# GpSimd's pauses between the scatters of a graph kernel are taken out

**Trace summary.** How to read it: one execution, slowest core, us unless ns; L and a number is a source line. 1 busy time by engine, 2 the same in 40 slices (tenths; PEclk the granted TensorE clock), 3 DMA queues, 4 the chain that set the end, 5 groups by cost and what they waited for, 6 DMA issues and landing times. The chain is left out here.

```text
span 6894.9 us, 114300 instructions
## 1 busy us (share of the span) xinstructions
PE 5100.2 (74%) x28673; PEld 3413.1 (50%) x28958; DVE 2048.3 (30%) x4409; ACT 1071.2 (16%) x2670; POOL 3249.0 (47%) x3312
## 2 busy tenths in 40 slices
PE   1333467777777878777887787876788869999988
PEld 0222345555544444444444444444444448888876
DVE  7734533333432222322224222222222252000012
ACT  2523400000110000200002000011000032222221
POOL 2887844444455555455554555545555505000014
PEclk9975588888888898889998898988898989999998
DMA  7045144444455555555555555555555532111112
GB/s 260 0 67 155 51 131 132 132 123 135 116 170 152 157 154 151 149 154 161 158 161 148 156 156 154 154 133 170 157 158 152 154 93 73 46 58 58 49 48 90
DMA packets 447911, 874.84 MB, mean 127 GB/s; under 512 B 115730, under 2 KB 261016, under 8 KB 444746
## 3 DMA queue, kind: packets, MB, share of 16 engines
q0 software_dynamic: 184544, 526.38, 27.3%
q10 hardware_dynamic: 97068, 178.12, 8.7%
q1 hardware_dynamic: 166078, 167.82, 7.9%
HBM read 725.48 MB, written 146.57 MB: 126 GB/s over the span
## 5 line engine op out<-in xcount | busy, mean ns | idle before, releaser
L1238 POOL DMA_INDIRECT sets<-rows,index x2480 | 2353.5, 949 | 2038.2 <-issue 704.1
L1930 PE MATMUL bank<-resid,arena 128*128 128x512 bf16 x3920 | 1384.6, 395 | 110.2 <-issue 109.2
L1931 PE MATMUL bank<-sets,arena 128*128 128x256 bf16 x4116 | 1159.8, 282 | 93.1 <-issue 83.6
L1859 PE MATMUL bank<-sets,row_out 128*128 x2348 | 875.2, 408 | 304.8 <-issue 252.3
L1860 PE MATMUL bank<-sets,row_out 128*128 x2432 | 703.2, 289 | 115.5 <-issue 108.1
L1930 PEld LDWEIGHTS bank<-resid,arena 128*128 128x128 bf16 x4116 | 418.1, 102 | 638.5 <-issue 230.4
L2269 PE MATMUL bank<-sets,arena 128*128 128x256 f32 x2480 | 636.0, 390 | 51.6 <-ACT arena L2287 36.1
L453 POOL DMA_INDIRECT dense<-sets x399 | 508.8, 1275 | 223.2 <-issue 106.3
L1560 DVE TENSOR_SCALAR summed<-bank,dinv 128x256 f32<-128x256 f32 x196 | 94.5, 482 | 1618.9 <-remote 1119.2
L1268 ACT ACTIVATE index<-arena x620 | 127.8, 206 | 2869.6 <-issue 1335.2
L1859 PEld LDWEIGHTS bank<-sets,row_out 128*128 x2432 | 246.8, 101 | 626.3 <-issue 413.8
(11 more groups left out here) (400 smaller groups left out, 5658.3 us busy)
## 6 DMA issues: line engine op xcount, KB each, us to landing
arena<-dense ACTq DMA_DIRECT2D x315, 384.0 KB
arena<-dense ACTq DMA_DIRECT2D x105, 416.0 KB
sets<-rows,index POOLq DMA_INDIRECT x2480
dense<-arena SPq DMA_DIRECT2D x21, 1568.0 KB, 20.9
rows<-resid SPq DMA_DIRECT2D x40, 384.0 KB, 2.6
rows<-resid SPq DMA_DIRECT2D x30, 512.0 KB, 3.9
expert_in<-zero SPq DMA_DIRECT2D x14, 1024.0 KB
expert_out<-zero SPq DMA_DIRECT2D x14, 1024.0 KB
```

The lines of the kernel that those rows point to most:

```text
L1238: pool.indirect_dma_start(got0_words[:, j, 0:W0 // 2] if first else got[:, j, :], None, rows0 if first else rows, bass.IndirectOffsetOnAxi ...
L1859: pe.matmul(to[:, 0:2 * D], ones, rows_here[:, a:a + 2 * D], start=start, stop=False)
L1930: pe.matmul(bank[:, 5, 0:2 * D], cells, high_parts[:, s, :], start=t == 0, stop=False)
L1931: mm = pe.matmul(bank[:, 5, D:2 * D], cells, low_parts[:, s, :], start=False, stop=False)
```

**Old kernel.**

- time, median of 3 runs: 6871.82 us (6860.15 to 6875.47)
- profiled execution: its own time, its span: 6896.53 us, 6894.9 us
- TensorE matmul busy: 5100.2 us (74%)
- VectorE busy: 2048.3 us (30%)
- ScalarE busy: 1071.2 us (16%)
- GpSimd busy: 3249.0 us (47%)
- the scatters (L453), 399 of them: 508.8 us busy, mean 1275 ns
- the pauses (L440), 99 of them: 912 to 926 ns each
- first and last start of a scatter: 119.6 us, 839.3 us

**Computes.**

```python
def _mpnn(x, edge_index, edge_attr, mlp_w, mlp_b, ew1, ew2, bn_g, bn_b):
    n = x.shape[0]
    row, col = (edge_index[0], edge_index[1])
    deg = jax.ops.segment_sum(jnp.ones((edge_index.shape[1],), x.dtype), col, num_segments=n)
    dinv = jnp.where(deg > 0, deg ** (-0.5), 0.0)
    norm = dinv[row] * dinv[col]
    h = x
    for l in range(N_LAYERS):
        edge_fea = jnp.concatenate([edge_attr[:, 3:] @ ew1[l], edge_attr[:, 0:3] @ ew2[l]], axis=-1)
        msg = norm[:, None] * (h[row] + edge_fea)
        agg = jax.ops.segment_sum(msg, col, num_segments=n)
        h = jax.nn.relu(jnp.concatenate([h, agg], axis=1) @ mlp_w[l] + mlp_b[l])
...
x = x + _L0_gnn_ref(_layernorm(x, axis=-1), edge_index, edge_attr_4, ...)
x = x + _L0_ffn_ref(_layernorm(x, axis=-1)[None], ...)[0]
```

**Patch.**

`rest`, which fills the scratch tile, is removed with its calls, its tile `idle` and its semaphore `rested`. The scatters, their order and their waits stay.

```diff
-REST_W = 960
-BURST = 4
...
         trash = sb("trash", [P, 1])
-        idle = sb("idle", [P, REST_W])
-        rested = sem("rested")
-        rests = [0]
...
-        def rest(pool):
-
-            rests[0] += 1
-            if rests[0] > 1:
-                pool.wait_ge(rested, rests[0] - 1)
-            pool.memset(idle[:], 0.0).then_inc(rested, 1)
-
         def scatter_round(pool, j):
 
             for i in range(ND):
-                if (j * ND + i) % BURST == BURST - 1:
-                    rest(pool)
                 if i % QT == 0:
```

**Outcome.** Run time went up by 1.9%.

The kernel without the pauses takes 7003.87 us (median of 10 runs, 6956.96 to 7060.59) against 6872.53 us before: a ratio of 1.0189, with a 95% interval of 1.0151 to 1.0227. It is slower by 1.9%. The profile after is of an execution of 7070.99 us, the slowest and one that counts as a slow run, with a span of 7069.3 us; so the two profiled spans lie 174.4 us apart and the medians 131.3 us.

The account below looks back on a forecast made before the run. It took GpSimd's scatters to set the time of the three stages. Gains of 14, 15.5 and near 25 us, together 54.5 us off 6872.53, gave a forecast of 6817 us, with a range from 6798 to 6846 us.

Parts of the forecast that it names:

- GpSimd sets the end of each stage: All three stages: each waits for its scatters; TensorE stands 97.4 and 79.8 us before the second and third stage.
- a pause costs 0.78 us where nothing else holds the scatters back: Free scatters: pause 0.91 us, next scatter starts after 0.17 us in place of 0.30; 0.78 us a pause.
- the gain of 54.5 us: Three stages together: 14, 15.5 and near 25 us; nothing later takes it back, since the layers wait for the last scatter.
- 25 us were to be won: Third stage: 47 pauses, at most 37 us; VectorE hides some, leaving some 30, and other work caps the gain near 25.
- 15.5 were to be won in the second: Second stage: 21 pauses, nearly all free, so 15.5 us gained.
- pauses are hidden while VectorE is busy throughout: First stage, 158 to 284 us: pitch 3.07 us, with a pause 3.09, so taking pauses out gives nothing.
- the first stage's forecast: First stage: free tail of about 97 us holds 16 of 31 pauses, 12.5 us; a little from its start makes 14.
- The other side that was named: Some 250 free scatters wait for DMA queue room, 1.55 us over 1.46: 22 us more, 6894 us; slower by over 0.2%: 0.06.

**Why the prediction was wrong.**

- **That GpSimd sets the end of each stage** was right of the kernel before: TensorE stood 97.4 and 79.8 us at the barriers for it. It stopped being right with the change, after which TensorE stood 3.8 and 11.3 us there and GpSimd 82.9 and 58.7.
- **That a pause costs 0.78 us where nothing else holds the scatters back** was right. Without pauses the 84 scatters of the second stage started within 105.5 us, 1.27 us apart; that is the pitch of 0.96 + 0.30 us that was reckoned with.
- **That the gain of 54.5 us stays, since other work only caps it in the third stage:** this step failed. It took the other engines' work to last as long as before, whatever GpSimd does beside it. The main cause of the slowdown is that scatters issued every 1.27 us hold the other engines up, and at 1.46 us they do so hardly at all. With the pauses the third stage took 320.1 us, without them 444.1; with the pauses cut from 0.91 to 0.11 us (scatters at 1.27 us where nothing else held them back, 1.38 on average) 444.6, and the kernel was slower by 2.15%; with the same idle time spread over all scatters, 0.33 us each (1.46 us), 321.4, and the kernel was 0.45% off the time before. Where 25 us were to be won, the third stage lost 124; where 15.5 were to be won in the second, it lost 28.
- **What is held up:** TensorE's signals to ScalarE (16.75 us late in the second stage; in the third ScalarE stood 44.73 us at a stretch) and loads whose addresses come from registers (SyncE's 21 took 122.86 us in place of 27.77). Each register instruction of such a load took SyncE some 0.70 us in place of 0.04 at most (medians). These were not on the path before, because GpSimd's own scatters were.
- **That pauses are hidden while VectorE is busy throughout,** so that the scatters keep their pitch of 3.07 us without them, failed as well. It described the trace of before, but between 158 and 284 us GpSimd issued 42 scatters with the pauses and 79 to 88 in the four profiled runs without them or with 0.11 us in their place. Here the first stage's forecast was 14 us won. With pauses of 0.11 us VectorE stayed busy for 120.44 of the 126 us and the stage was 65 us shorter; with pauses in the third stage alone it was 36 shorter; in the profiled run without any pauses VectorE's busy time fell to 51.91 us and the stage lost 4. So there was more to be won here than was reckoned, and how much of it the lateness of the others takes back differs from run to run; what decides that is not settled.
- **The other side that was named,** that scatters would wait for room in the DMA queue and go at 1.55 us, had the right direction and the wrong mechanism. Where the gain was lost, in the second and third stages, the scatters went at 1.27 us to the end, and SyncE's 15 fills went through among them in 72.15 us, before 78.19. Writing half of the entries, without pauses, left the kernel 1.4% slower than before.

Why 1.27 us is too quick is read from how long the others stay late: in the second stage until 512.15 us, 11.6 us after the last of 84 scatters, in the third until 825.91 us, 26.6 us after the last of 189. That is 1.40 and 1.41 us a scatter from the first one on, an estimate that agrees with the second and third stages of all runs: 1.20, 1.27 and, on average, 1.38 us were too quick, 1.46 us and more were not.

Two things stay open. What needs the 1.4 us was not found: it is neither the DMA engines (no packet moved between 505 and 513 us) nor the number of entries (with half of them, written without pauses, the same reckoning gives 1.40 us), nor GpSimd's being busy (with fills of 1.07 us in place of the scatters the kernel took 0.9714 of the time before). And of the 174.4 us between the two profiled spans, 18 lie behind the first gather, where the change touches nothing. They are no sign of it: from there to the end it was 6048.2 us before and 6066.2 without pauses, but also 6070.5 with two pauses at every eighth scatter and 6076.0 with the pauses in the third stage alone.

**What to carry to other kernels.**

An instruction that does nothing can be a limiter. Before a pause, a fill or a detour is taken out of a stream of GpSimd's indirect DMAs, look at what the other engines do in the stretches where these DMAs already follow each other without a gap; if there is nothing to see because the others had nothing to do there, the trace doesn't bear the forecast. What counted here was the average distance of the indirect DMAs, 1.46 us against 1.27, and not the shape of the gap: fills of 0.33 us ahead of each served about as well as 0.91 us ahead of every fourth. Useful GpSimd work in the place of the fills, a later start of the loads or fewer indirect DMAs may serve better; none of these was run.

**What the runs showed of the hardware.**

The lateness comes in steps. In the second stage of after ScalarE starts at 437.91, 460.31 and 482.71 us, 22.40 us apart each time. In the third, ScalarE's pairs of loads come 11.20 us apart (timeline of after):

```profile
588.34 0.70 ACTq L1407 DMA_DIRECT2D sets<-in_dst_dram  x1
...
591.15 0.69 ACTq L1407 DMA_DIRECT2D sets<-in_src_dram  x1
...
599.54 0.70 ACTq L1407 DMA_DIRECT2D sets<-in_dst_dram  x1
...
602.35 0.69 ACTq L1407 DMA_DIRECT2D sets<-in_src_dram  x1
...
610.74 0.70 ACTq L1407 DMA_DIRECT2D sets<-in_dst_dram  x1
```

That is 16 and 8 times the 1.40 us a scatter that the drains give, as if these engines got their turn every so many scatters' worth of that work. The 0.70 us that SyncE's register instructions took, in place of 0.03 to 0.04, are half of it; the start of a fill, whose address is constant, took 0.53 us with and without pauses. No run tells why these multiples.

ScalarE and TensorE are among the engines that wait. The Trainium skill's page "SBUF — State Buffer", section "Who interferes with whom", says that only VectorE and GpSimd contend for a shared port, and that TensorE and ScalarE never wait on anyone. By that the 16.75 us between TensorE's end and ScalarE's start are no matter of these ports; the runs here show the wait and don't name its place.

The Trainium skill's page "DMA: Bandwidth & Descriptors", section "Issuing engines are not separate DMA queues", calls the time that a sequencer needs to start a DMA usually small relative to the DMA itself. The trace agrees with it for the fills: the start of one took 0.53 us, and 15 that waited for one another took 72.15. Among scatters at 1.27 us SyncE got to a load every 5.85 us, and 0.70 us of that was the instruction that starts it.

The gathers of the layers seem to do the same. With fills in place of the scatters, so that only gathers are left, the timeline has this in the first layer:

```profile
651.74 0.95 POOL L1236 DMA_INDIRECT sets<-rows,index  x1 [0.30 <-issue]
...
652.99 0.95 POOL L1236 DMA_INDIRECT sets<-rows,index  x1 [0.30 <-issue]
655.93 0.18 DVE L1508 TENSOR_TENSOR sets<-sets 128x16 f32 x1 [3.31 <-issue]
656.43 0.39 PE L1852 MATMUL bank<-sets,row_out 128*128 x1 [10.65 <-issue]
...
656.95 0.20 ACT L1266 ACTIVATE index<-arena  x1 [15.50 <-remote]
```

Gathers come 1.25 us apart up to 652.99 us, and a few microseconds after the last of them TensorE and ScalarE go on, having stood 10.65 and 15.50 us. It was seen and not tested.
